# Attention and expert layer on one core: the first expert block's gate product ahead of the second block's rows, ring loads in another order, the last block's transposes ahead of the first last sum, router transpose later

## The chip, the core and the metric

One core of a Trainium2 chip runs the kernel. Its engines are TensorE (PE), VectorE (DVE), ScalarE (ACT), GpSimd (POOL) and SyncE (SP, which here only issues transfers); 16 DMA engines serve all transfers of the core. The metric is the device time of one execution in microseconds, as the median of several runs. TensorE's clock has two levels, 1.2 and 2.4 GHz; the profile's granted clock of 0.50 is the lower and 1.00 the higher.

## The reference, cut to what matters

```python
x = x + mha(layernorm(x), ctx, ctx)          # 4 batches of 256 tokens, 256 wide, 16 heads, causal
t = layernorm(x)                             # 1024 tokens
logits = t @ router_weight.T + router_bias   # 16 experts
top_val, top_idx = top_k(logits, 4)
scores = softmax(top_val) scattered to 16 columns
gate_up = einsum('th,ehd->etd', t, gate_up_proj) + gate_up_proj_bias
gate, up = min(gate_up[..., ::2], 7), clip(gate_up[..., 1::2], -7, 7)
glu = gate * sigmoid(1.702 * gate)
out = einsum('etd,edh->eth', (up + 1) * glu, down_proj) + down_proj_bias
x = x + (out * scores.T[:, :, None]).sum(0)
```

All tensors are float32. The shapes are x and ctx (4, 256, 256), gate_up_proj (16, 256, 512), down_proj (16, 256, 256).

## The kernel before, in words

The kernel has a front (attention and routing, to about 122 us), a loop over expert blocks (to about 264 us) and an end. Every engine runs a list of instructions in order, and waits on semaphores stand in those lists; what stands behind a waiting instruction on the same engine waits too.

**Front.** `steps` is one list of units (kind, batch, number) that TensorE, VectorE, ScalarE and GpSimd all walk. T transposes stacked queries and keys (four 128x128 transposes each), X forms scores by rows whose maxima VectorE takes (`row_max`, L1008), M transposes those maxima (`maxima_t`, L1487), S forms scores by columns for ScalarE's exponentials, V weighs the values, O turns the output. Batch 0 begins with T 0 to 7, X 0 to 11 and M 0; the list goes on with T 0, 1, 2 of batch 1, M 1 of batch 0, T 3, 4, 5 of batch 1, S 0 of batch 0, T 6, X 0 and 1 of batch 1, S 1, X 2 and 3, S 2, X 4 and 5, T 7, S 3, S 4, X 6 and 7, the first two V of batch 0, M 0 of batch 1, and so on. The maxima that `max_rows_t` (L1012) copies go by a small transfer of the SyncE queue (L460) into the query rows, and S 0 waits for it. Three banks of PSUM serve T, X, M, O in turn once S has begun.

The router's weights (16 x 256) are centred by VectorE (`centre_weights`, L1080, three small instructions), transposed by TensorE (`router_t`, L1668) and copied by VectorE (`small_weights`, L1074). In the kernel before, `centre_weights` stands ahead of the copy of M 0 of batch 0, `router_t` ahead of M 1 and `small_weights` with `block_tables` (L1089) after its copy. `weigh` (L1517) waits for `small_weights` at its first unit, and the SyncE queue waits for the transpose before it loads expert 4 over the router's weights (L466).

**Expert loop.** Each of 40 blocks takes 128 gathered rows, in two halves of 64 rows with an expert each. The lower half's weights are in `w_all` (all 16 experts, loaded by `load_weights`, L437), the upper half's come through a ring of three in `w_ring`: `ring_gate_up` (L509, 512 KB, waits for the product of three blocks before, the third load also for `b_rows_full`) and `ring_down` (L518, 256 KB, waits for the down product of three blocks before). The rows come by indirect gathers of GpSimd (L705, seven ahead). Per block TensorE does `x_turn` (L1754, two transposes, two blocks ahead), `gate_up` (L1766, eight matmuls), `h_turn` (L1789, two transposes), `down` (L1796, eight matmuls); VectorE and ScalarE evacuate, ScalarE does the sigmoid and the scaling, and GpSimd scatters the rows out (L711). In the kernel before, TensorE turns the rows of blocks 0 and 1 before the first product, and the SyncE queue loads experts 14 and 15 (needed from block 7, L1774) after ring block 2, once the fourth gather has landed (L531 to 533).

**End.** The scattered rows of the first 37 blocks are read back in eight reads of 512 KB (L544) as four planes for each of eight tiles. VectorE sums the planes of tiles 0 to 3, 6 and 7 (`planes_of`, L1412), TensorE those of tiles 4 and 5 (`planes_sum`, L1829). The last three blocks don't go through memory: `last_sum` (L1817) spreads them over the tokens by one-hot products, a high part (made by ScalarE) and a low part (`last_low`, L1383, by VectorE) for each of the three. `out_rows` (L1421) adds planes and sums. ScalarE copies TensorE's planes (L956), and the SyncE queue writes the output.

Of the kernel before, what the change touches and what calls it, by code (L numbers as in the profile page):

```python
# [19 lines left out]
P = 128  # L20
# [8 lines left out]
def xattn_moe(nc, x, ctx_in, w_router, b_router, w_gu, b_gu, w_dn, b_dn, score_dram, out):  # L29
# [16 lines left out]
    NB = T * TOP_K // P + E // 2  # L46
# [14 lines left out]
    with ExitStack() as es:  # L61
# [374 lines left out]
        def _(sp):  # L436
# [85 lines left out]
                             w_dn[bass.ds(expert_of_block(i), 1), :, :].rearrange("a (k p) n -> p (a k) n", p=P)  # L522
                             ).then_inc(dn_in[i % W_RING], 16)

            ring_gate_up(0)
            ring_gate_up(1)
            ring_down(0)
            ring_down(1)
            ring_gate_up(2)
            ring_down(2)  # L530
            sp.wait_ge(x_got[3], 16)  # L531
            for e in range(14, 16):
                load_weights(e, w_last)
            for i in range(W_RING, NB + 2):
                if i < NB:
                    ring_gate_up(i)
                if W_RING <= i - 2:
                    ring_down(i - 2)
            sp.wait_ge(xt_full, NB)
            for r in range(O_RING):  # L540
                sp.wait_ge(o_out[r], 16 * len(range(r, NS, O_RING)))
# [419 lines left out]
        def _(dve):  # L961
# [302 lines left out]
            for kind, b, n in steps:  # L1264
                if kind == "T" and t_use(n)[2] == 0:
                    if not by_act(n):
                        queries_out(dve, b, n)
                    if b == 0 and n == 2:
                        queries(1)
                elif kind == "X":  # L1270
                    row_max(b, n)
                    if b >= 2 and n == 5:
                        x1_rows(b - 2)
                    if b >= 2 and n == 7:
                        variance(b - 2, 1)
                elif kind == "M":
                    if b == 0 and n == 0:
                        centre_weights()
                    max_rows_t(b, n)
                    if b == 0 and n == 1:  # L1280
                        small_weights()
                        block_tables()
                elif kind == "O" and n == TB - 1:
                    if b == B - 1:
                        last_x1()
                    else:
                        attn_out(b)
                    if b == 2:
                        x1_rows(b)
                    if b >= 2:  # L1290
                        variance(b, 1)
                elif kind == "S":
                    if n == 2 and b + 2 < B:
                        queries(b + 2)
                    if n == 5 and 1 <= b < B - 1:
                        tokens(b - 1)
                elif kind == "L":
                    router_logit(b)
                    if b == 0:
                        tokens(B - 2)  # L1300
                    router_top(b)
                elif kind == "R":
                    places(b)
                    if b == 0:
                        router_scores(0)
# [89 lines left out]
            for i in range(NB):  # L1395
                gate_out(i)
                up_out(i)
                if i >= 1:
                    h_turned(i - 1)
                gated(i)  # L1400
                hidden(i)
                if i == HOTS_AT - 1:
                    last_rows()
                if HOTS_AT <= i < HOTS_AT + 2 * NT:
                    row_hots(i - HOTS_AT, i - HOTS_AT + 1)
                elif i >= HOTS_AT + 2 * NT:
                    row_hots(2 * (i - HOTS_AT) - 2 * NT, 2 * (i - HOTS_AT) - 2 * NT + 2)
            last_low(0)
            h_turned(NB - 1)
            last_low(1)  # L1410

            def planes_of(tiles):  # L1412

# [13 lines left out]
                                  ALU.add).then_inc(sum_ready, 1)  # L1427

            planes_of(slice(0, 2))
            last_low(2)  # L1430
            planes_of(slice(2, 4))
            out_rows(slice(0, 2))
            out_rows(slice(2, 4))
            for t in (6, 7):
# [5 lines left out]
        def _(pe):  # L1440
# [234 lines left out]
            for kind, b, n in steps:  # L1675
# [4 lines left out]
                elif kind == "X":  # L1680
                    row_scores(b, n)
                elif kind == "M":
                    if b == 0 and n == 1:
                        router_t()
                    maxima_t(b, n)
                elif kind == "S":
                    scores(b, n)
                elif kind == "V":
                    weigh(b, n)
                elif kind == "O":  # L1690
                    output(b, n)
                elif kind == "Y":
                    tokens_t(b)
                elif kind == "K":
                    router_logits(b, n)
                elif kind == "D":
                    fill(PVB, n)
                elif kind == "L":
                    router_logits(b, PARTS[b][1] - 1)
                elif kind == "R":  # L1700
                    ranks(b)
# [137 lines left out]
            pe.wait_ge(slot_row_ready, 1)  # L1839
            fill(2, 5)  # L1840
            x_turn(0)
            x_turn(1)
            for i in range(NB):
                if i == NS + 1:
                    down(i - 2)
# [2 lines left out]
                    down(i - 2)  # L1848
                if i >= 1:
                    h_turn(i - 1)  # L1850
                if i + 2 < NB:
                    x_turn(i + 2)
                if i == NB - 2:
                    open_tail()
            down(NB - 2)
            last_sum(0)
            h_turn(NB - 1)
            down(NB - 1)
            last_sum(1)
            last_sum(2)  # L1860
# [26 lines left out]
```

## Time and profile before

| | |
|---|---|
| time, median of 3 runs (lowest, highest) | 285.12 us (284.86, 285.96) |
| the profiled execution's own time | 285.13 us |
| its span, first to last instruction | 283.4 us |
| mean granted clock of TensorE | 0.946 |
| busy share TensorE, VectorE, ScalarE, GpSimd | 88%, 65%, 66%, 53% |
| chain that ended last | TensorE 65%, VectorE 19%, transfers 8% |

The span is what the views count from 0; the time has 1.7 us more around it. A share of busy time is a mean over three stages with different limits, so the argument is read from the stretch that each edit lies in.

### The profile page before, as it was taken

Reading aid. Unit: us, or ns where it says so; the run is one execution under the profiler, and the core shown is the slowest. Engines: PE = TensorE matmul, PEld = TensorE weight load, DVE = VectorE, ACT = ScalarE, POOL = GpSimd, SP = SyncE. Lnnn points to the kernel's source line nnn. Section 1 sums busy time; section 2 is a strip of 40 time slices with the busy share of each in tenths; the row PEclk is TensorE's granted clock in tenths of the full one; section 3 lists DMA queues with packets and bytes.
Section 4 is the critical chain, followed back from the end, with each engine's and each line's share of the span. In section 5 each row is a group of like instructions: output and inputs, shape, how many; then the busy total and the mean of one; then the engine's idle time right before and its main releaser. Section 6 shows DMA issues by size and latency. Waiting matters only on the chain.

```text
span 283.4 us, 6635 instructions
## 1 busy us (share of the span) xinstructions
PE 248.5 (88%) x1795; PEld 139.9 (49%) x1795; DVE 183.0 (65%) x499; ACT 186.2 (66%) x378; POOL 150.8 (53%) x213
## 2 busy tenths in 40 slices
PE   7796999769879945877699999999999999999884
PEld 7665657537547634442244444444444444443561
DVE  3897663894793788852546555655666666665684
ACT  2423545635456677554658888888888888888710
POOL 6881381761452697953145666666556666643000
PEclk9997589988999995797999999999999999999999
DMA  7903308607103999889978999999999999897794
GB/s 235 295 3 107 119 23 285 218 2 261 38 3 106 350 412 393 275 264 350 345 262 276 324 305 331 328 317 325 295 347 312 332 307 334 282 330 263 250 389 153
DMA packets 44579, 71.89 MB, mean 254 GB/s; under 512 B 3792, under 2 KB 26464, under 8 KB 44288
## 3 DMA queue, kind: packets, MB, share of 16 engines
q1 hardware_dynamic: 40576, 60.79, 62.5%
q0 software_dynamic: 3696, 10.43, 11.3%
q8 instruction: 16, 0.26, 0.5%
q10 hardware_dynamic: 272, 0.26, 0.3%
q14 instruction: 19, 0.16, 0.3%
HBM read 60.19 MB, written 11.21 MB: 252 GB/s over the span
## 4 chain that ended last, share of the span: by engine, by line
PE 65%; DVE 19%; DMA 8%; issue 4%; POOL 1%; SPq 1%; ACT 1%; POOLq 0%; ACTq 0%; DVEq 0%
PE ps L1779 25%; PE ps L1802 11%; DVE neg_max L1008 7%; PE ps L1793 5%; PE ps L1478 3%; PE ps L1758 3%; DMA w_all<-pair_rows 3%; PE ps L1459 3%; PE ps L1511 3%; PE ps L1484 2%; PE ps L1535 2%; DMA ctx_tok<-y_rows,slot_tok 2%; PE ps L1833 1%; DVE stats L972 1%; DMA x_tok<-in_x_dram 1%
## 5 line engine op out<-in xcount | busy, mean ns | idle before, releaser
L1779 PE MATMUL ps<-w_all,q_norm 128*64 x160 | 78.5, 613 | 2.9 <-issue 2.9
L1782 PE MATMUL ps<-w_ring,q_norm 128*64 128x512 f32 x160 | 78.5, 613 | 0.0
L711 POOL DMA_INDIRECT pair_rows<-y_ext,slot_row x37 | 42.0, 1134 | 47.7 <-ACT y_ext L919 47.7
L890 ACT ACTIVATE ps<-bias_all 64x512 f32 x80 | 47.7, 596 | 2.9 <-issue 0.9
L705 POOL DMA_INDIRECT ctx_tok<-y_rows,slot_tok x40 | 39.0, 976 | 14.0 <-issue 11.9
L615 POOL TENSOR_SCALAR_AFFINE_SELECT w_all<-w_all 128x256 f32<-128x256 f32 (+1 forms) x48 | 23.1, 499 | 40.2 <-ACT w_all L761 39.4
L1802 PE MATMUL ps<-w_all,o_t 128*64 x160 | 41.2, 380 | 1.9 <-DVE o_t L1392 1.9
L919 ACT ACTIVATE y_ext<-ps,ctx_tok 64x256 f32<-64x256 f32 x80 | 37.5, 468 | 7.0 <-PE ps L1805 2.6
L1346 DVE TENSOR_SCALAR v_aug<-ps 128x256 f32<-128x256 f32 x40 | 17.0, 425 | 37.6 <-PE ps L1782 36.8
L1805 PE MATMUL ps<-w_ring,o_t 128*64 128x256 f32 x160 | 41.2, 380 | 0.0
L761 ACT ACTIVATE w_all<-ps 128x512 f32<-128x512 f32 x48 | 25.7, 599 | 19.8 <-PE ps L1511 19.8
L1802 PEld LDWEIGHTS ps<-w_all,o_t 128*64 128x64 f32 x160 | 21.7, 137 | 29.4 <-issue 23.7
L1779 PEld LDWEIGHTS ps<-w_all,q_norm 128*64 128x64 f32 x160 | 18.9, 137 | 33.3 <-issue 33.2
L1008 DVE TENSOR_REDUCE neg_max<-ps 128x2 f32<-128x512 f32 (+1 forms) x48 | 30.5, 683 | 7.4 <-PE ps L1484 7.3
L1392 DVE COPY o_t<-ps 128x256 f32<-128x256 f32 x40 | 17.0, 424 | 19.3 <-PE ps L1793 19.3
L909 ACT ACTIVATE v_aug<-v_aug 128x256 f32<-128x256 f32 x40 | 16.7, 417 | 14.7 <-DVE v_aug L1346 14.7
L1805 PEld LDWEIGHTS ps<-w_ring,o_t 128*64 128x64 f32 x160 | 21.7, 137 | 0.0
L1478 PE MATMUL ps<-qk_t 64*128 64x256 f32 (+1 forms) x128 | 14.9, 333 | 6.6 <-DVE neg_max L1008 3.7
L1364 DVE SCALAR_TENSOR_TENSOR o_t<-v_aug 128x256 f32<-128x256 f32 x40 | 17.0, 426 | 4.0 <-issue 0.4
L1459 PE MATMUL ps<-ident,w_all 128*128 128x128 f32 x128 | 18.1, 289 | 1.6 <-POOL w_all L598 1.6
L1782 PEld LDWEIGHTS ps<-w_ring,q_norm 128*64 128x64 f32 x160 | 18.9, 137 | 0.0
L1758 PE MATMUL ps<-ident,ctx_tok 128*128 128x128 f32 x80 | 15.7, 278 | 2.8 <-DMA ctx_tok<-y_rows,slot_tok 2.8
(193 smaller groups left out, 441.0 us busy)
## 6 DMA issues: line engine op xcount, KB each, us to landing
w_ring<-_L_ffn_gate_up_proj_dram SPq DMA_DIRECT2D x40, 512.0 KB, 6.0
w_ring<-in_L_ffn_down_proj_dram SPq DMA_DIRECT2D x40, 256.0 KB, 5.5
w_all<-_L_ffn_gate_up_proj_dram SPq DMA_DIRECT2D x16, 512.0 KB, 5.0
w_all<-in_L_ffn_down_proj_dram SPq DMA_DIRECT2D x16, 256.0 KB, 5.8
pair_rows<-zeros SPq DMA_DIRECT2D x4, 1024.0 KB, 6.2
bias_all<-n_gate_up_proj_bias_dram SPq DMA_DIRECT2D x2, 2048.0 KB, 11.5
w_all<-pair_rows SPq DMA_DIRECT2D x8, 512.0 KB, 7.7
x_tok<-in_x_dram SPq DMA_DIRECT2D x4, 256.0 KB, 4.3
```

What stands on the lines that cost most here:

```text
L705: pool.indirect_dma_start(out=xg[:, i % XG, :], out_offset=None, in_=y_dram[:, :], in_offset=bass.IndirectOffsetOnAxis(ap=slot_tok[:, i:i ...
L711: pool.indirect_dma_start(out=pair_dram[:, :], out_offset=bass.IndirectOffsetOnAxis(ap=slot_row[:, i:i + 1], axis=0), in_=o_sb[:, i % O_RI ...
L761: act.activation(prob[:, u % P_RING, :], ps[:, u % ST_RING, :], ACT.Exp, scale=SC).then_inc(exp_done, 1)
L890: act.activation(ps[own, i % 2, :], bias_all[own, bass.ds(e, 1), :].rearrange("p a n -> p (a n)"), ACT.Copy).then_inc(bias_put, 1)
L919: ins = act.activation(o_sb[own, i % O_RING, :], ps[own, 6 + i % 2, 0:D], ACT.Copy, scale=xg[own, i % XG, bass.ds(e + D, 1)])
L1008: dve.tensor_reduce(neg_max[:, b % 2, t, p0 // 4, s, p0 % 4:p0 % 4 + np_], ps[:, work_bank(u), :].rearrange("p (a k) -> p a k", k=keys), A ...
L1459: tr = pe.transpose(ps[:, bank, j * P:(j + 1) * P], src[:, b % 2, t, 2 * pair:2 * pair + 2, :].bitcast(F32) .rearrange("p h c -> p (h c)") ...
L1758: tr = pe.transpose(ps[:, 2 + i % 2, k * P:(k + 1) * P], xg[:, i % XG, k * P:(k + 1) * P], ident[:, :])
L1779: pe.matmul(ps[0:R, i % 2, :], x_t[:, i % 3, k, 0:R], w_all[:, bass.ds(experts[i], 1), k * 2 * F:(k + 1) * 2 * F].rearrange("p a n -> p (a ...
L1782: mm = pe.matmul(ps[R:P, i % 2, :], x_t[:, i % 3, k, R:P], w_ring[:, i % W_RING, k * 2 * F:(k + 1) * 2 * F], start=False, stop=(k == KD - ...
L1802: pe.matmul(ps[0:R, 6 + i % 2, 0:D], hid_t[:, i % 2, f, 0:R], w_all[:, bass.ds(experts[i], 1), at:at + D].rearrange("p a n -> p (a n)"), s ...
L1805: mm = pe.matmul(ps[R:P, 6 + i % 2, 0:D], hid_t[:, i % 2, f, R:P], w_ring[:, i % W_RING, at:at + D], start=(f == 0), stop=(f == FD - 1), s ...
```

## The change

Four things are moved, and little is added. On TensorE the turn of block 1's rows goes behind block 0's gate product, with two filler products in its old place. On the SyncE queue the three first ring loads of the gate weights go ahead of the three of the down weights, and experts 14 and 15 are loaded after ring blocks 4 and 5, without the wait for the fourth gather. In the last block the turn of the hidden rows goes ahead of the first last sum, and on VectorE its evacuation ahead of the first low part, the second low part behind the planes of tiles 0 and 1 and the third behind those of tiles 2 and 3. The centring of the router's weights goes behind M 1's copy, its transposes ahead of S 2 and their copy to S 3, and five transposes of the identity stand where the router's stood.

```diff
--- before.py
+++ after.py
@@ -522,20 +522,17 @@
                              w_dn[bass.ds(expert_of_block(i), 1), :, :].rearrange("a (k p) n -> p (a k) n", p=P)
                              ).then_inc(dn_in[i % W_RING], 16)
 
-            ring_gate_up(0)
-            ring_gate_up(1)
-            ring_down(0)
-            ring_down(1)
-            ring_gate_up(2)
-            ring_down(2)
-            sp.wait_ge(x_got[3], 16)
-            for e in range(14, 16):
-                load_weights(e, w_last)
+            for i in range(W_RING):
+                ring_gate_up(i)
+            for i in range(W_RING):
+                ring_down(i)
             for i in range(W_RING, NB + 2):
                 if i < NB:
                     ring_gate_up(i)
                 if W_RING <= i - 2:
                     ring_down(i - 2)
+                if i in (4, 5):
+                    load_weights(10 + i, w_last)
             sp.wait_ge(xt_full, NB)
             for r in range(O_RING):
                 sp.wait_ge(o_out[r], 16 * len(range(r, NS, O_RING)))
@@ -1274,11 +1271,9 @@
                     if b >= 2 and n == 7:
                         variance(b - 2, 1)
                 elif kind == "M":
-                    if b == 0 and n == 0:
-                        centre_weights()
                     max_rows_t(b, n)
                     if b == 0 and n == 1:
-                        small_weights()
+                        centre_weights()
                         block_tables()
                 elif kind == "O" and n == TB - 1:
                     if b == B - 1:
@@ -1290,6 +1285,8 @@
                     if b >= 2:
                         variance(b, 1)
                 elif kind == "S":
+                    if b == 0 and n == 3:
+                        small_weights()
                     if n == 2 and b + 2 < B:
                         queries(b + 2)
                     if n == 5 and 1 <= b < B - 1:
@@ -1405,9 +1402,8 @@
                     row_hots(i - HOTS_AT, i - HOTS_AT + 1)
                 elif i >= HOTS_AT + 2 * NT:
                     row_hots(2 * (i - HOTS_AT) - 2 * NT, 2 * (i - HOTS_AT) - 2 * NT + 2)
+            h_turned(NB - 1)
             last_low(0)
-            h_turned(NB - 1)
-            last_low(1)
 
             def planes_of(tiles):
 
@@ -1427,8 +1423,9 @@
                                   ALU.add).then_inc(sum_ready, 1)
 
             planes_of(slice(0, 2))
+            last_low(1)
+            planes_of(slice(2, 4))
             last_low(2)
-            planes_of(slice(2, 4))
             out_rows(slice(0, 2))
             out_rows(slice(2, 4))
             for t in (6, 7):
@@ -1681,9 +1678,12 @@
                     row_scores(b, n)
                 elif kind == "M":
                     if b == 0 and n == 1:
-                        router_t()
+                        for _ in range(5):
+                            pe.transpose(ps[:, PVB, 0:P], ident[:, :], ident[:, :])
                     maxima_t(b, n)
                 elif kind == "S":
+                    if b == 0 and n == 2:
+                        router_t()
                     scores(b, n)
                 elif kind == "V":
                     weigh(b, n)
@@ -1839,7 +1839,7 @@
             pe.wait_ge(slot_row_ready, 1)
             fill(2, 5)
             x_turn(0)
-            x_turn(1)
+            fill(3, 2)
             for i in range(NB):
                 if i == NS + 1:
                     down(i - 2)
@@ -1848,13 +1848,15 @@
                     down(i - 2)
                 if i >= 1:
                     h_turn(i - 1)
+                if i == 0:
+                    x_turn(1)
                 if i + 2 < NB:
                     x_turn(i + 2)
                 if i == NB - 2:
                     open_tail()
             down(NB - 2)
+            h_turn(NB - 1)
             last_sum(0)
-            h_turn(NB - 1)
             down(NB - 1)
             last_sum(1)
             last_sum(2)
```

## Rows read from the trace of the kernel before

**Rows 1.** Windows: stretch, length, busy per engine (instructions), granted clock, DMA share, GB/s.
```profile
22.20:42.53 20.33, 18.29 (x134) 12.20 (x134) 13.16 (x34) 9.45 (x18) 9.17 (x16) 0.66 0.27 87
...
24.50:38.10 13.60, 13.09 (x77) 8.77 (x79) 7.58 (x21) 7.75 (x15) 6.02 (x10) 0.50 0.35 117
...
58.70:60.70 2.00, 0.00 (x0) 0.00 (x0) 2.00 (x6) 0.00 (x0) 1.28 (x4) 1.00 0.00 0
...
62.05:65.40 3.35, 3.21 (x28) 1.52 (x25) 2.90 (x6) 1.24 (x3) 1.35 (x2) 0.50 0.48 164
...
130.00:140.00 10.00, 9.10 (x42) 3.06 (x38) 5.20 (x14) 6.62 (x13) 0.94 (x1) 0.83 1.01 343
...
139.10:142.00 2.90, 0.00 (x1) 0.00 (x1) 1.00 (x3) 2.14 (x5) 1.18 (x2) 1.00 1.06 403
...
160.00:240.00 80.00, 80.00 (x486) 35.57 (x484) 49.04 (x133) 70.62 (x146) 51.20 (x49) 1.00 0.96 321
```
**Rows 2.** Timeline, front: start, length, engine, line, operation [idle before <- releaser].
```profile
19.70 1.47 PE L1459 MATMUL ps<-ident,w_all 128*128 128x128 f32 x12
...
23.13 0.29 PE L1672 MATMUL ps<-ident,w_all 16*128 16x16 f32 x2 [1.96 <-DVE w_all L1087]
...
51.04 1.29 DVE L1008 TENSOR_REDUCE neg_max<-ps 128x2 f32<-128x512 f32 x2 [0.30 <-PE ps L1484]
```
**Rows 3.** Chain that ended last, front: start, length, what.
```profile
22.21 0.32 DVE columns L1083
...
23.07 0.33 DVE w_all L1017
...
24.25 1.69 DMA qk_t<-w_all
...
41.23 1.30 DVE neg_max L1008 x2
```
**Rows 4.** The warm-up's line: matmul lengths in ns, minimum/median/maximum.
```profile
L1666 PE MATMUL ps<-ident x36: 272/421/475, 1.6 to 8.3; 128*128 128x128 f32 x36
```
**Rows 5.** Timeline of TensorE at the start of the expert loop.
```profile
126.67 0.44 PE L1758 MATMUL ps<-ident,ctx_tok 128*128 128x128 f32 x2 [0.86 <-DMA ctx_tok<-y_rows,slot_tok]
...
129.07 0.44 PE L1758 MATMUL ps<-ident,ctx_tok 128*128 128x128 f32 x2 [1.96 <-DMA ctx_tok<-y_rows,slot_tok]
...
142.00 0.64 PE L1779 MATMUL ps<-w_all,q_norm 128*64 x1 [2.90 <-issue]
```
**Rows 6.** Chain: block 3's first down product, and the fourth read's issue.
```profile
143.94 0.20 PE ps L1802
...
265.52 0.43 SPq L544
```
**Rows 7.** Timeline of the SyncE queue (SPq): issues at the loop's start.
```profile
132.19 0.38 SPq L438 DMA_DIRECT2D w_all<-_L_ffn_gate_up_proj_dram  x1
...
134.87 3.91 SPq L514 DMA_DIRECT2D w_ring<-_L_ffn_gate_up_proj_dram  x3
```
**Rows 8.** Landings, last number us from issue: issued 125.00, 132.19, 134.87, 265.52.
```profile
ctx_tok<-y_rows,slot_tok POOLq DMA_INDIRECT x1, 6.0
...
w_all<-_L_ffn_gate_up_proj_dram SPq DMA_DIRECT2D x1, 512.0 KB, 4.0
...
w_ring<-_L_ffn_gate_up_proj_dram SPq DMA_DIRECT2D x1, 512.0 KB, 6.9
...
w_all<-pair_rows SPq DMA_DIRECT2D x1, 512.0 KB, 7.3
```
**Rows 9.** Timeline of VectorE and TensorE in the last stretch.
```profile
273.35 1.22 DVE L1416 TENSOR_TENSOR w_all<-w_all 128x1024 f32<-128x1024 f32 x1
...
274.24 1.12 PE L1824 MATMUL ps<-last_lo,row_hot_c 128*128 128x256 f32 x8
...
274.60 0.69 DVE L1418 TENSOR_TENSOR w_all<-w_all 128x512 f32<-128x512 f32 x1
...
275.55 3.67 PE L1833 MATMUL ps<-w_all,ident 128*128 128x512 f32 x8 [0.19 <-DMA w_all<-pair_rows]
```

## The prediction

> **What bounds the kernel now.** I read the page's chain first (part 4: TensorE carries two thirds of it, VectorE a fifth, transfers under a tenth), then the windows by stage [rows 1], then the timeline where TensorE stands idle, then the transfers' landings. The four edits lie in three places, so three stretches matter.
>
> Front, batch 0's row maxima up to batch 1's: the chain runs through VectorE until 22.21, where the last row maximum of batch 0 ends, through three small centring instructions (22.21 to 23.07), the copy of the maxima (to 23.40), their transfer (landed 25.94) and from there through TensorE alone until VectorE reads the last maxima of batch 1, which end at 42.53 [rows 1, 3]. TensorE had stood idle 1.96 us for the router weights [rows 2]; its granted clock then reads 0.50 (1.2 GHz) from 24.5 to 38.1, and TensorE is busy 13.09 of those 13.60 us [rows 1]. So the half clock is what bounds that stretch; VectorE is busy 13.16 of 20.33 us.
>
> Start of the expert loop: TensorE has turned the first rows by 127.11, then waits 1.96 us for the second gather, although the first product needs only the first [rows 5]. Block 3's product waits 2.90 us more [rows 5]. Its ring load was issued at 134.87, behind two experts' weights issued from 132.19, and took 6.9 us to land, at 141.8 [rows 7, 8]. From there to 264 TensorE does not wait: 486 matmuls in 80.0 us, 20 to a block, are 3.29 us a block, with the DMA engines at a share of 0.96 [rows 1].
>
> End: the planes read back land, TensorE's plane sum starts 0.19 us after it could at best [rows 9], and ScalarE's copy and an output transfer follow. TensorE's last sum ends only 0.2 us before the planes are there: there is next to no slack.
>
> **The front edit.** Centring (0.86 us) goes behind both copies of the maxima, so the first copy ends at 22.54, and the rows land 2.54 us after it as before: 25.1 instead of 25.94. VectorE's total stays; T1.4's copy keeps its place, about 25.2. On TensorE the two router transposes leave the place where they waited; five transposes of the identity take it. Twelve transposes at full clock take 1.47 us [rows 2], so five take 0.6, inside the wait for the last row maximum. After them TensorE idles some 0.5 us, turns maxima and stacks (0.4 + 1.5), idles about 1.0 until the rows land. The router transposes and their copy (0.3 and 0.2 us) now fall between batch 0's third and fourth score steps; the SyncE queue's wait for them, ahead of expert 4's load, stands behind batch 1's first maxima, which come later, so nothing queues on it. The first value product waits for the copy; VectorE reaches it about 1 us before.
>
> What this gives hangs on the clock. If it stays at 1.0, the stretch is VectorE's: 13.16 us of work [rows 1], six pairs of row maxima each with 0.30 us until TensorE refills a bank, as at full clock later [rows 2], 0.4 for the first scores: 22.2 + 13.2 + 1.8 + 0.4 = 37.6 against 42.53, so **-4.9**. If it falls all the same, the gain is the 0.86 us of the earlier rows, -0.9 at most. I take -4.9: the longest idle in that place shrinks from 1.96 to about 1.0, and the work between holds it. That transposes alone hold the clock is seen in the warm-up, 36 of them and nothing else: the slowest take 475 ns, the median 421, the fastest 272, so the clock rose among them [rows 4].
> The Trainium skill (TensorE: Matmul & The Clock Gate, "Part 4: PE-mode transpose") says that a transpose doesn't count as busy for the gate in the same way and full clock doesn't engage for it. By that rule the dummies hold nothing, and the time would be that of the first rival, 281.7. The trace disagrees, by the warm-up's 475 and 272 ns.
>
> **The start of the loop.** The second turn goes behind the first product; two filler products stand ahead of it (the run of five of that kind before the first turn takes 1.25 us, so 0.5), and ScalarE's evacuation of the first rows (0.4) hides all but 0.1. Product 0 starts at 127.6 instead of 129.5. A product takes 1.94 us at full clock (142.00 to 143.94 [rows 5, 6]): to 129.55. Turn 1 (0.44, its rows are there at 129.0) to 130.0. Turn 2 waits for the third gather, 125.00 + 6.0 = 131.0 [rows 8]: this is the wait that takes the removed one's place, 1.0 us, and product 1 is queued behind it. Product 1 runs 131.5 to 133.45; two turns, 0.6; product 2 at 134.05; block 3's product 3.3 later, at 137.4. ScalarE meets turn 1's evacuation, then its table load, before the first sigmoid, but the hidden rows are wanted only at 133.45, and are done by about 133.1.
> The ring: with the first three product loads ahead of the down loads, load 2 comes about 2 us sooner, loads 0 and 1 of the down weights some 2 us later and still well ahead of 136. Load 3 no longer stands behind experts 14 and 15. It takes the place in the queue that expert 14's first load had, which landed at 132.19 + 4.0 = 136.2 [rows 7, 8]: ahead of 137.4. So product 3 gains 142.0 - 137.4 = **-4.6**.
> The 1.57 MB of experts 14 and 15 now go in among loads 4 to 6. From 136.2 to the landing of product load 6 the queue holds four ring pieces (0.52 three times, 0.26), those 1.57 MB, and three gathers with row writes (0.27 each): 4.2 MB. At the 343 GB/s of 130 to 140 [rows 1] this is 12.3 us, landing 148.5, while product 6 is due at 137.4 + 9.9 = 147.3: a stall of 1.2. At the 403 GB/s seen while TensorE stood idle (139.1 to 142.0) there is none; at worst, with the loop's engines at 0.96 already, all 1.57 MB is paid, 4.6 us. I take **+1.2**, by the row of the same mix; ends 0 and 4.6.
>
> **The last block.** Turning the last hidden rows ahead of the first of the three last sums lets the last down product, and with it the third part's high half, come about 0.8 us sooner. But VectorE's last low half now stands behind the sum of planes 2 and 3, which waits for the fourth read: issued 265.52, landing 7.3 later, 272.8 [rows 6, 8]. That sum takes 1.22 and 0.69 us (273.35 to 275.29 with its gap [rows 9]), so from about 272.9 to 274.85, and the low half 0.43 more: 275.3. Before, it was ready at 273.44. TensorE's last eight products (1.12 us, 274.24 before) wait for it, and the plane sum waits behind them: 275.3 + 1.1 = 276.4 instead of 275.55, **+0.9**, all on the end. If the fourth read were earlier by 0.9, it would cost nothing; if TensorE's 1.9 us idle there lowered the clock, the plane sum's 3.67 us could cost up to 3.7 more.
>
> **Sum.** The profiled run took 285.13 (span 283.4 and 1.73 around it), 0.01 above the median of 285.12. 285.13 - 4.9 - 4.6 + 1.2 + 0.9 = **277.7**. What is gained ahead of 122 carries: between 42.5 and 122 the chain has no transfer in it, and the loads there are triggered by the work. A second low stretch, 62.05 to 65.40, follows 2.0 us of idle TensorE [rows 1]; it may go or stay, worth up to half of it, -1.7, which I leave to the range.
>
> **Rivals.**
> Clock falls in the front all the same (0.2). For: the idle of 1.0 us and a stretch of nothing but transposes; two idles of 2 us brought falls. Against: the warm-up, and an idle of 2.90 us at 139.1 after which the clock stayed at 1.0 [rows 1]. Then -0.9 in place of -4.9: 281.7.
> The loads of experts 14 and 15 are paid in full (0.1): the share of 0.96 speaks for it, the 403 GB/s against it. 277.7 + 3.4 = 281.1.
> All of it goes well (0.08): no stall, the second low stretch gone, 274.8 or a little less.
> It doesn't do what it says (0.04): the front at half clock and the loads paid in full together, 285.1, no change.
> Slower (0.03): the clock falls in more places than before. Place: batches 1 to 3, where VectorE's row maxima and residual sums leave TensorE idle 2 us (58.7 to 60.7), and the last sums. Price: a stretch like that of the front costs 4.0 us (4.9 less 0.9). Before has one of that length ahead of the routing; it decides from the third, with the front's own: 281.7 + 4.0 + 4.0 = 289.7. For: which idle brings a fall is not fixed (2.90 us brought none). Against: the shifted batches keep their idles' lengths.
> The forecast itself has 0.55.
>
> **Range and chances.** The low end is 274.0: no stall, the second low stretch gone, most of the last block's 0.9 gone too. The high end is 282.0, which takes in both rivals near 281. About 0.5% is what a measurement of this kernel can tell from no change, so 283.7 and 286.5 are the bounds: faster 0.93, same 0.04, slower 0.03.
>
> **What would show it.** Right: granted clock 1.0 between 24 and 38 and batch 1's maxima done near 37.6; product 0 starting about 2 us before turn 1's place in the old order; no wait ahead of product 3; a wait of about 1 us near product 6; last low half behind the planes and a plane sum that starts about 1 us after its planes have landed. Wrong: a half clock in the front; a wait at product 3 to 7 above 2 us in total; a plane sum that starts with its planes.

## The result and the profile after

The changed kernel takes 282.57 us (median of 26 runs, 279.68 to 285.86), the kernel before beside it 284.39 (26 runs, 281.62 to 287.91): a ratio of 0.9934, 95% interval 0.9904 to 0.9964, or 1.8 us faster. The forecast was 277.7, 7.4 below the profiled execution, with a range up to 282.0. The profiled execution of the changed kernel took 281.35, with a span of 279.2 and 2.15 around it. The ratios leave out executions more than 1.5% above the fastest of their kernel; since the kernel before scattered from 281 to 289 us, the difference in us of the means over all executions taken side by side stands beside each as "means" (here -2.1).

Windows of the changed kernel, with the columns of [rows 1]: the front, the second low stretch, and the loop from 142 to 151.

```profile
22.23:38.91 16.68, 13.24 (x134) 8.81 (x134) 13.50 (x34) 9.32 (x18) 9.22 (x16) 1.00 0.34 111
...
57.00:64.25 7.25, 7.10 (x48) 4.93 (x49) 4.29 (x12) 2.28 (x4) 1.93 (x3) 0.53 0.44 148
...
142.00:151.00 9.00, 8.07 (x46) 3.20 (x44) 4.76 (x13) 7.00 (x15) 4.75 (x5) 1.00 1.06 384
```

Beside the first of [rows 1], the stretch between the two batches' row maxima shrank from 20.33 to 16.68 us, and the granted clock in it rose from 0.66 to 1.00. That looks like the forecast, but it is chance: the experiments show that the kernel before can take 17.07 us there and the changed kernel 18.00.

TensorE's timeline at the loop's start, to be read beside [rows 5]:

```profile
124.32 0.44 PE L1758 MATMUL ps<-ident,ctx_tok 128*128 128x128 f32 x2 [0.64 <-DMA ctx_tok<-y_rows,slot_tok]
...
125.42 0.64 PE L1779 MATMUL ps<-w_all,q_norm 128*64 x1 [0.23 <-ACT q_norm L900]
...
127.29 0.44 PE L1758 MATMUL ps<-ident,ctx_tok 128*128 128x128 f32 x2
129.03 0.44 PE L1758 MATMUL ps<-ident,ctx_tok 128*128 128x128 f32 x2 [1.30 <-DMA ctx_tok<-y_rows,slot_tok]
...
135.17 0.64 PE L1779 MATMUL ps<-w_all,q_norm 128*64 x1
...
148.01 0.42 PE L1802 MATMUL ps<-w_all,o_t 128*64 x1 [0.79 <-issue]
```

The second turn (127.29) follows the first product without a wait, the third (129.03) waits 1.30 us for its gather, and block 3's product (135.17) waits for nothing. A small stall comes at 147.2 to 148.0, ahead of the down product of block 4.

The timeline of the last stretch, to be read beside [rows 9]:

```profile
267.82 1.23 DVE L1412 TENSOR_TENSOR w_all<-w_all 128x1024 f32<-128x1024 f32 x1 [1.65 <-DMA w_all<-pair_rows]
...
269.80 0.42 DVE L1383 TENSOR_TENSOR last_lo<-y_ext,last_hi 128x256 fp32r<-128x256 f32 x1
270.28 1.02 PEld L1824 LDWEIGHTS ps<-last_lo,row_hot_c 128*128 128x128 f32 x8 [2.10 <-DVE last_lo L1383]
270.28 1.22 PE L1824 MATMUL ps<-last_lo,row_hot_c 128*128 128x256 f32 x8 [1.90 <-DVE last_lo L1383]
...
271.34 3.59 PE L1833 MATMUL ps<-w_all,ident 128*128 128x512 f32 x8
```

VectorE waits 1.65 us for the fourth read, the third low part comes behind it, and TensorE idles 1.90. The last read that the plane sum waits for is the sixth, issued at 261.11; its landing row ends with the us from issue to landing:

```profile
w_all<-pair_rows SPq DMA_DIRECT2D x1, 512.0 KB, 9.2
```

So its planes had landed at 270.3. The plane sum starts 1.07 us behind them, where the kernel before started it 0.14 behind (275.41 to 275.55).

### The profile page after: what moved, and what is told of

It is laid out like the page before. It is cut to its first block, busy times and chain, and to the rows that moved or that the text cites. A ratio compares the mean times of both kernels' runs of the same rounds, so it can differ in the third digit from the quotient of the medians.

```text
span 279.2 us, 6648 instructions
## 1 busy us (share of the span) xinstructions
PE 245.2 (88%) x1802; PEld 138.2 (50%) x1802; DVE 183.2 (66%) x499; ACT 186.2 (67%) x378; POOL 150.7 (54%) x213
## 4 chain that ended last, share of the span: by engine, by line
PE 63%; DVE 21%; DMA 8%; issue 4%; POOL 1%; ACT 1%; SPq 1%; POOLq 0%; ACTq 0%; DVEq 0%
PE ps L1779 24%; PE ps L1802 11%; DVE neg_max L1005 8%; PE ps L1793 5%; PE ps L1475 3%; PE ps L1758 3%; PE ps L1456 3%; DMA w_all<-pair_rows 3%; DMA ctx_tok<-y_rows,slot_tok 2%; PE ps L1508 2%; PE ps L1532 2%; PE ps L1481 2%; PE ps L1543 1%; DVE stats L969 1%; DMA x_tok<-in_x_dram 1%
## 5 line engine op out<-in xcount | busy, mean ns | idle before, releaser
L1779 PE MATMUL ps<-w_all,q_norm 128*64 x160 | 77.1, 604 | 0.4 <-ACT q_norm L900 0.2
L1782 PE MATMUL ps<-w_ring,q_norm 128*64 128x512 f32 x160 | 77.2, 605 | 0.0
L1475 PE MATMUL ps<-qk_t 64*128 64x256 f32 (+1 forms) x128 | 13.8, 312 | 7.7 <-DVE neg_max L1005 4.9
L1456 PE MATMUL ps<-ident,w_all 128*128 128x128 f32 x128 | 17.6, 284 | 2.3 <-POOL w_all L595 2.3
L900 ACT ACTIVATE q_norm<-ps 128x256 f32<-128x256 f32 x40 | 15.3, 382 | 4.0 <-PE ps L1758 3.1
```

What stands on the lines that cost most here:

```text
L1456: tr = pe.transpose(ps[:, bank, j * P:(j + 1) * P], src[:, b % 2, t, 2 * pair:2 * pair + 2, :].bitcast(F32) .rearrange("p h c -> p (h c)") ...
L1779: pe.matmul(ps[0:R, i % 2, :], x_t[:, i % 3, k, 0:R], w_all[:, bass.ds(experts[i], 1), k * 2 * F:(k + 1) * 2 * F].rearrange("p a n -> p (a ...
L1782: mm = pe.matmul(ps[R:P, i % 2, :], x_t[:, i % 3, k, R:P], w_ring[:, i % W_RING, k * 2 * F:(k + 1) * 2 * F], start=False, stop=(k == KD - ...
```

## The experiments

**The kernel before again, twice.** The same kernel, unchanged.

> The kernel before, unchanged, looked at once more. Theory A (whether the front's idle TensorE brings the half clock differs from execution to execution, so the profile of before showed one of two cases): granted clock 1.0 over most of 24 to 38 in at least one of the two looks, batch 1's row maxima then done near 39.5 instead of 42.5, time 282 to 283. Theory B (the half clock is there in every execution of before, and the changed kernel gives the front's gain back later): 0.50 from about 24.5 to 38 again, maxima done at 42.5, time near 285.

> The same kernel, a second look. Theory A: its low-clock stretches lie elsewhere than in the first look or in the profile shown, and the time differs by 1.5 us or more from at least one of the two. Theory B: the same stretches at the same places within 0.5 us, time within 0.5 us.

They took 283.61 and 281.63 us. The windows of the second, and the line of granted clock (tenths, 40 slices of the span) of the profile before and of the second of these:

```profile
22.25:39.32 17.07, 13.14 (x133) 8.79 (x134) 13.36 (x33) 9.42 (x18) 9.35 (x16) 1.00 0.33 105
```
```profile
PEclk9997589988999995797999999999999999999999
```
```profile
PEclk9999999999999975795999999999999999999999
```

Same instructions, the same idle of 1.96 us ahead of the router's transposes, and no low stretch between 22 and 39 (the second profile has one in the routing, from 101.6, as every profile of the kernel before has): 17.07 us instead of 20.33. The half clock on which the first term of the sum rests belongs to an execution, not to the kernel.

**The front's edit alone.**

```diff
-                    if b == 0 and n == 0:
-                        centre_weights()
                     max_rows_t(b, n)
                     if b == 0 and n == 1:
-                        small_weights()
+                        centre_weights()
...
-                        router_t()
+                        for _ in range(5):
+                            pe.transpose(ps[:, PVB, 0:P], ident[:, :], ident[:, :])
...
```

> Only the router's edits: centring behind both copies, transposes and their copy later, five transposes of the identity. Theory A: the front itself runs at clock 1.0 and batch 1's maxima are done near 38.9 in the profile, but in the median the gain is small, 0.9 to 1.5 us, since part of the executions of before have no half clock there; executions of both kernels spread over 4 us. Theory B: 3.6 us at batch 1's maxima in every execution, of which the longer half clock at 57 to 64 takes back 1.6: 2.0 us in the median.

Ratio 0.9993 (0.9953 to 1.0034), means -0.3. Its windows:

```profile
22.22:40.09 17.87, 15.39 (x133) 10.68 (x134) 13.15 (x34) 9.44 (x18) 9.20 (x16) 0.81 0.33 104
27.25:34.25 7.00, 6.89 (x43) 5.04 (x44) 4.66 (x10) 4.10 (x8) 3.23 (x7) 0.51 0.42 139
```

With the dummies (the five transposes of the identity) in place the clock fell all the same, at 27.25. The edit is worth nothing that these 12 executions can tell, with a standard deviation of 1.6 us.

**The loop's edit alone, and each half of it.** The first has both the ring's order and TensorE's; the second TensorE's only, the third the ring's only.

```diff
-            x_turn(1)
+            fill(3, 2)
...
+                if i == 0:
+                    x_turn(1)
```
```diff
...
-            sp.wait_ge(x_got[3], 16)
-            for e in range(14, 16):
-                load_weights(e, w_last)
...
+                if i in (4, 5):
+                    load_weights(10 + i, w_last)
```

> Only the start of the expert loop: first product ahead of the second turn, ring loads in the new order, experts 14 and 15 behind ring blocks 4 and 5. Theory A (the loop is the whole gain, the front gives next to nothing in the median): ratio about 0.991, -2.7 us; in the profile the wait of 2.9 to 3.2 us ahead of block 3's product is gone, product 3 starts 15.7 us after the tokens of the slots are known instead of 20, and 1 to 1.3 us of waits stand near block 6 or 7. Theory B (each edit gives what the forecast said, -3.4 here, and the front's gain is lost by an interplay of the three): -3.4 us here, and loop and front together -7 or more.

> Only TensorE's order at the loop's start (second turn behind the first product, filler products); the queue of transfers as before. If what is late at block 3 is its ring load behind experts 14 and 15: product 0 starts 1.7 to 2 us sooner, and product 3 still waits, now about 4.5 us, for a load that lands 0 to 1 us sooner: 0 to -1 us, ratio 0.996 to 1.000. If TensorE's own order sets the block: -1.9 us or more.

> Only the transfers' order (ring loads by need, experts 14 and 15 behind ring blocks 4 and 5); TensorE as before. If the late load was the cause: the wait of about 3 us ahead of product 3 goes, -2.5 to -3 us, ratio 0.990; what is left to the whole loop edit (-4.4) is the 1.9 us of the second turn. If both edits are needed together, each alone gives under 1 us.

Both halves: 0.9844 (0.9794 to 0.9893), means -2.3. TensorE's order only: 1.0036 (0.9980 to 1.0092), means +0.2. The ring's only: 0.9971 (0.9920 to 1.0022), means -3.4; here ratio and means disagree (the medians are 281.60 and 285.50), and the trace decides. TensorE and the SyncE queue with TensorE's order only:

```profile
128.95 0.44 PE L1758 MATMUL ps<-ident,ctx_tok 128*128 128x128 f32 x2 [1.65 <-DMA ctx_tok<-y_rows,slot_tok]
132.42 0.64 PE L1779 MATMUL ps<-w_all,q_norm 128*64 x1 [0.58 <-DMA w_ring<-_L_ffn_gate_up_proj_dram]
138.86 1.11 PE L1779 MATMUL ps<-w_all,q_norm 128*64 x1 [3.06 <-issue]
```
```profile
129.90 0.38 SPq L438 DMA_DIRECT2D w_all<-_L_ffn_gate_up_proj_dram  x1
...
132.61 2.86 SPq L514 DMA_DIRECT2D w_ring<-_L_ffn_gate_up_proj_dram  x3
```
And with the ring's order only:
```profile
126.32 0.44 PE L1755 MATMUL ps<-ident,ctx_tok 128*128 128x128 f32 x2 [1.66 <-DMA ctx_tok<-y_rows,slot_tok]
...
134.84 0.64 PE L1776 MATMUL ps<-w_all,q_norm 128*64 x1
```
```profile
129.38 2.75 SPq L514 DMA_DIRECT2D w_ring<-_L_ffn_gate_up_proj_dram  x2
132.17 0.47 SPq L438 DMA_DIRECT2D w_all<-_L_ffn_gate_up_proj_dram  x1
```

Where load 3 still stands behind experts 14 and 15 (132.61 behind 129.90), the early first product only makes the wait for it begin earlier: 3.06 us instead of 2.90, and product 3 runs its first matmul in 1.11 us instead of 0.64, at half clock. Where load 3 goes first, the 1.66 us wait for the second gather stays and product 3 waits for nothing. From the end of VectorE's `slot_tok` instruction (119.36 and 119.31) to product 3 it is 19.50 us with TensorE's order only and 15.53 with the ring's only, against 20.20 before and 15.65 with the whole change. So the late ring load was the cause, and TensorE's order adds nothing to it. Which part of the ring's edit makes the load earlier, its place ahead of the experts or the wait that is gone, no run took apart.

**The last block's edit alone, and its transposes alone.** The second moves only the turn of the last hidden rows and its evacuation; the low parts keep their old places.

```diff
+            h_turned(NB - 1)
             last_low(0)
-            h_turned(NB - 1)
...
+            h_turn(NB - 1)
             last_sum(0)
-            h_turn(NB - 1)
```

> Only the last block's edits: hidden rows turned ahead of the first last sum, the second and third low parts behind the planes. Theory A and B alike: the third low part waits for the fourth read and two plane sums, the plane sum on TensorE starts about 1.3 us after its planes have landed, +0.9 to +1.4 us, slower by 0.3 to 0.5 per cent. A rival: the earlier high parts make up for it, 0 to -0.3 us.

> The kernel before with the last hidden rows turned and evacuated ahead of the first last sum, but all low parts in their old places ahead of the planes that they stood before. If the loss of the last block comes from the third low part behind the planes of tiles 2 and 3: none is left, ratio 1.000, the plane sum starts as its planes land. If it comes from the turn itself: +0.3 per cent as in tail_only.

The whole edit: 1.0033 (0.9988 to 1.0079), means +1.5. The transposes alone: 0.9971 (0.9937 to 1.0006), means -0.5. The last stretch with the whole edit alone:

```profile
271.25 1.23 DVE L1415 TENSOR_TENSOR w_all<-w_all 128x1024 f32<-128x1024 f32 x1 [0.18 <-DMA w_all<-pair_rows]
...
273.72 1.22 PE L1824 MATMUL ps<-last_lo,row_hot_c 128*128 128x256 f32 x8 [0.42 <-DVE last_lo L1386]
...
275.06 3.67 PE L1833 MATMUL ps<-w_all,ident 128*128 128x512 f32 x8
```

Here the fourth read came almost when VectorE was ready (0.18), and the plane sum started 0.14 us behind its planes. So how much the edit costs within the span hangs on when that read lands; in five profiles of kernels with the whole change or the whole change and a filler the plane sum starts 1.04 to 1.07 behind its planes, 0.9 more than the 0.14 of before. But the time outside of the span is 2.13 to 2.24 us in each of the 82 executions with the moved low parts, and 1.68 to 1.88 in every other execution: 0.4 more. Why is open.

**Front and loop without the last block's edit, and the changed kernel again.** The first and the third kernel below are the same: the front's and the loop's hunks shown above, and nothing of the last block's. The second adds filler products to it where TensorE stood idle in the front and the routing:

```diff
+                    if b == 0 and n == 0:
+                        pe.wait_ge(ffn_consts, 9)
+                        fill(PVB, 5)
                     scores(b, n)
...
+                    if b < 2 and n == 1:
+                        fill(PVB, 4)
...
+            fill(3, 6)
```

> Front and loop edits, the last block as before. Theory A: about as loop_only, -2.7 to -3.2 us, ratio 0.989 to 0.991. Theory B: -7 to -8 us, since the last block then takes nothing back.

> As no_tail, with filler products on TensorE in the places where it idles 1.4 us or more ahead of the loop: before batch 0's first scores (5), behind the maxima of batches 2 and 3 (8 narrow ones), behind the output turns of batches 0 and 1 (4), before the ranks and turns of the routing (three times 6). Each stands in an idle that is longer than itself. Theory A: no low-clock stretch is left ahead of 120, the executions lie closer together than 4 us, and the median gains 1.5 to 3 us over no_tail: this is what chance takes from both kernels. Rival: the clock is not the reason of the spread; the same spread, and a time that is equal or longer by the fillers.

> Front and loop edits once more, beside the whole change. If the parts add up: 0.9 us (0.3 per cent) below the whole change, ratio 0.984 to 0.986. If the earlier 0.9846 was the draw of six executions: 0.988 or above.

> The changed kernel, unchanged, on the chip of the three runs beside it. If the parts add up (loop -4.4, front 0, last block +0.9): ratio 0.987 to 0.989. If the last block costs more behind the two other edits than alone: 0.992 to 0.994, and the plane sum starts 1.5 us or more after its planes have landed.

Without the last block's edit 0.9846 (0.9807 to 0.9885) and, on another occasion, 0.9858 (0.9783 to 0.9933); means -3.9 and -5.5. With fillers 0.9826 (0.9787 to 0.9865), means -4.4, 0.6 below the same kernel without them where 1.5 to 3 was expected; low stretches are left ahead of 120 (105.2 to 108.7, and from 115.5). The changed kernel again 0.9944 (0.9899 to 0.9988), means -2.7. So leaving out the last block's edit is worth 2.4 (ratios, whose intervals overlap) to 2.8 us (means) beside the changed kernel of the same occasion, more than the 1.3 that the trace shows (0.9 in the span, 0.4 outside).

With fillers, TensorE's idle ahead of batch 0's first scores is 0.35 us instead of 1.44, and the stretch between the maxima is at full clock:

```profile
25.46 0.50 PE L1508 MATMUL ps<-qk_t 64*128 64x256 f32 x4 [0.35 <-DMA qk_t<-w_all]
```
```profile
22.20:38.86 16.66, 14.16 (x138) 9.27 (x139) 13.49 (x33) 9.32 (x18) 9.25 (x16) 1.00 0.36 110
```

**What in the last block costs it.** The changed kernel with the low parts back in their old places; then the changed kernel with six fillers ahead of the last low part's sum, where TensorE idles; then this one and the changed kernel side by side.

```diff
             last_low(0)
+            last_low(1)
...
             planes_of(slice(0, 2))
-            last_low(1)
-            planes_of(slice(2, 4))
             last_low(2)
+            planes_of(slice(2, 4))
```
```diff
+                    if k == LAST - 1 and part == 1:
+                        fill(4, 6)
```

> The changed kernel, with VectorE's low parts back in the old order (low 1 ahead of the sum of planes 0 and 1, low 2 ahead of that of planes 2 and 3); the last transposes stay ahead of the first sum. Theory A (the low part's place costs it all): plane sum 0.1 us behind the landing of its planes instead of 1.0, and the ratio of the kernel without the last block's edit, 0.984 to 0.987. Theory B (the early transposes cost part of it): 0.989 to 0.992, though the plane sum starts with its planes.

> The changed kernel with six filler products on TensorE ahead of the last low part's sum, where it stood idle for 1.90 us. Theory A (the last block costs 2.4 us in company because the plane sum runs at half clock in some executions after that idle): 1 to 1.5 us below the changed kernel, ratio 0.988 to 0.991. Theory B (the cost is the low part's place on VectorE and 0.43 us outside of the span, not the clock): as the changed kernel, ratio 0.993 to 0.996.

> The changed kernel, unchanged, beside the next kernel on one chip. Theory A (half clock in the plane sum of some executions): its mean lies 1 to 1.5 us above that of the kernel with fillers ahead of the last low part's sum. Theory B (only the low part's place and the time outside of the span): no more than 0.5 us apart. In both the profile shows the plane sum about 1.0 us behind the landing of its planes and 2.2 us outside of the span; batch 1's maxima at 38.8 to 39.1 if the front's clock stays at 1.0, at 41 or later if not.

> The changed kernel with six filler products ahead of the last low part's sum, as in the run before. Theory A: mean 1 to 1.5 us below the changed kernel's of the same call. Theory B: within 0.5 us of it.

Low parts back: 0.9834 (0.9766 to 0.9902), means -4.1. With fillers 0.9891 (0.9822 to 0.9960), means -3.2, with no changed kernel beside it. Side by side, the changed kernel 0.9972 (0.9924 to 1.0020), with fillers 0.9966 (0.9928 to 1.0005), means -2.0 and -1.8: no difference that 12 executions each can tell. In all six profiles with the moved low parts the plane sum takes 3.59 to 3.67 us, as before, so a half clock after that idle is not seen in any. The last stretch with the low parts back:

```profile
270.39 0.43 DVE L1383 TENSOR_TENSOR last_lo<-y_ext,last_hi 128x256 fp32r<-128x256 f32 x1 [0.93 <-ACT last_hi L921]
...
273.47 3.67 PE L1833 MATMUL ps<-w_all,ident 128*128 128x512 f32 x8 [0.73 <-DMA w_all<-pair_rows]
```

TensorE waits for the planes again (0.73), and the time outside of the span is 1.8. The low parts' places cost it, the early transposes nothing that shows. The means with their scatter (6 to 12 executions of 0.8 to 2.3 us standard deviation each) put the cost at 0.9 to 2.8 us; 1.3 lies within.

This kernel's profile fell on an execution with a low front, 283.19 us, while four of its six runs took 278.6 to 280.8. TensorE's timeline ahead of batch 1's first scores and the window behind, of this kernel, then of the changed one:

```profile
26.80 0.51 PE L1508 MATMUL ps<-qk_t 64*128 64x256 f32 x4 [1.42 <-DMA qk_t<-w_all]
```
```profile
28.00:38.50 10.50, 10.17 (x69) 6.89 (x74) 6.52 (x12) 6.18 (x12) 6.40 (x10) 0.51 0.31 114
```
```profile
25.51 0.50 PE L1508 MATMUL ps<-qk_t 64*128 64x256 f32 x4 [1.44 <-DMA qk_t<-w_all]
```
```profile
28.00:38.50 10.50, 9.06 (x102) 5.71 (x98) 8.37 (x16) 6.72 (x13) 8.29 (x14) 1.00 0.24 79
```

The lists of instructions are the same up to here, and so is the idle (1.42 and 1.44 us). One execution lost the clock for 10 us, the other did not.

**Fillers alone, and all together.** The kernel before with fillers on TensorE only (those of the diff with the fillers above, and in place of the first group ten transposes ahead of the router's); then front, loop, fillers and the early transposes, the low parts in their old places.

```diff
+                        for _ in range(10):
+                            pe.transpose(ps[:, PVB, P:2 * P], ident[:, :], ident[:, :])
                         router_t()
```

> The kernel before, with filler products on TensorE alone, in places where it stands idle: ten transposes of the identity ahead of the router's two, eight 256-column products behind the first stack of maxima of batches 2 and 3, four behind the last scores of batches 0 and 1, and three groups of six in the routing. Theory A (chance of the clock): what the kernel before loses in the front is a half clock that comes in some executions and not in others; with the fillers it comes less often, so the median is 1 to 2.5 us lower (0.991 to 0.997) and the times spread less; batch 1's maxima end by 39.5 in the profile. Theory B (the clock is no part of the spread): ratio 0.999 to 1.004, spread as before.

> The front's and the loop's edits, the fillers on TensorE, and of the last block's edit only the early transposes (low parts in the old order). Theory A: as the same kernel without the early transposes or 0.3 us better, ratio 0.979 to 0.984 (278.8 to 280.2). Theory B (early transposes cost): 0.985 to 0.988.

Fillers alone: 0.9974 (0.9918 to 1.0029), means -0.6; the spread stays (280.61 to 286.18). Its profile has no low stretch between 22 and 39, but one at 59.6, one at 107.4, and one at the loop's start:

```profile
22.24:39.30 17.06, 13.19 (x134) 8.79 (x134) 13.38 (x33) 9.42 (x18) 9.34 (x16) 1.00 0.30 106
...
127.75:131.50 3.75, 3.75 (x12) 0.98 (x10) 1.42 (x4) 2.21 (x4) 0.51 (x1) 0.55 1.02 362
```

All together: 0.9879 (0.9806 to 0.9951), means -4.3, not apart from the kernels without the last block's edit. So fillers are not shown to pay, and a theory that the clock's chance explains the whole scatter of the kernel before is not borne out either: with a mean clock of 0.974 instead of 0.954 its executions scattered as much (1.8 and 2.1 us standard deviation). A part goes with the clock: over the 109 executions of the kernel before that ran beside the experiments, the time falls as the mean granted clock rises (correlation -0.77), and a straight line through them brings the scatter from 2.1 to 1.3 us. What the rest is stays open.

## Why the prediction was wrong, step by step

**The front's -4.9 is the step that failed**, in three ways.
First, the 42.53 that it was counted from: it is the end of batch 1's maxima in one execution with the half clock. Of eight profiles with the old order of the front and no fillers, two have the half clock from 24 to 38 (20.3 us between the maxima), one has a short one (17.6), five have none (17.05 to 17.07). The forecast subtracted a loss that only some executions have.
Second, the dummies. That "the work between holds it" is refuted: five of nine profiles with the new order and no fillers have a low stretch of 7 to 10 us between the two batches' maxima (17.9 to 19.2 us), four have none (16.67 to 16.92). Over all of them the stretch is 17.93 us on the average with the old order and 17.81 with the new. The idle that was to shrink from 1.96 to about 1.0 measured 1.42 to 1.48 in eight of the nine and 1.68 in the ninth. The warm-up's rows showed a clock that rose during transposes; they do not show that five transposes keep it, and I read them for both. What the rival said, that the clock falls all the same, is what happened in those five; its 281.7 is the nearest of the forecast's numbers.
The Trainium skill (TensorE: Matmul & The Clock Gate, "Part 4: PE-mode transpose") had said that transposes don't count as busy in the same way. The falls agree with it, though the idle of 1.4 us that follows the dummies, the maxima and the stacks may as well be the cause. The two profiles with fillers in that idle (16.66 and 16.79 us) keep the clock behind the same dummies; two are too few to tell, as four of nine keep it without.
Third, the size. Where the clock stays at 1.0 in both, the edit brings 17.06 to 16.68, -0.4; where it is low in both, some 20.3 to 19.2, -1.1. The end of the stretch was put at 37.6 and came at 38.91. VectorE's idle in it was put at 1.8 + 0.4; it is 16.68 - 13.50 = 3.2, of which these two rows of the changed kernel were not in the sum:

```profile
26.63 0.69 DVE L420 CAST qk_t<-ps 128x512 fp32r<-128x512 f32 x1 [0.69 <-PE ps L1456]
...
33.84 1.29 DVE L1005 TENSOR_REDUCE neg_max<-ps 128x4 f32<-128x512 f32 x2 [1.04 <-PE ps L1481]
```

VectorE waits 0.69 for the turned queries, and 1.04 ahead of the fourth pair of maxima.

**The loop's -4.6 + 1.2 was right.** From the end of VectorE's `slot_tok` (121.80 before, 119.52 after) to block 3's product it is 20.20 us before and 15.65 after, -4.55. To the start of the last matmul of the last gate product it is 141.8 and 138.5, -3.3: 1.25 of it is given back on the way, against the +1.2 forecast for the loads of experts 14 and 15. It is given back where they are loaded: from product 5 to 6 and from 6 to 7 it takes 3.48 and 4.44 us, and 3.32 in the blocks right behind and in the same two of the kernel before. The predicted waits are there: turn 2 waits 1.30 (forecast 1.0), product 3 none. Over eight profiles with the old order of ring loads and twelve with the new, the second distance is 142.6 and 138.7 on the average, -3.9. The cause was split as in the sum only in part: the ring's order brings all of it, while TensorE's was costed as if it had a share. One thing was not foreseen: each of the eight profiles with the old ring order has a half clock somewhere between 125 and 145, none of the twelve with the new.

**The last block's +0.9 was right within the span**: 1.07 less 0.14, 0.93, with the mechanism as told (fourth read, planes 2 and 3, third low part, last sums, plane sum), also the 1.9 us idle. The half clock feared in the plane sum did not come (3.59 us of it, 3.67 before). The 0.4 us outside of the span was missed.

**The other rivals.** The loads of experts 14 and 15 were not paid in full (1.25 of 4.6). The clock did not fall in more places than before; at the loop's start it fell in fewer. The second low stretch, left to the range, did not go: in the changed kernel's profile it took 7.25 us instead of 3.35, and the way from batch 1's maxima to the end of `slot_tok` 80.6 instead of 79.3, so 1.3 of the front's gain in this pair of profiles was lost again.

**The sum again**, from the profiles' averages: -0.1 for the front, -3.9 for the loop, +0.9 and +0.4 for the last block, -2.7, against measured differences of the means of -2.1, -2.7 and -2.0. The base counts too: the profiled execution's 285.13 lay 0.7 above the median of the 26 runs, three of which are the three that the forecast started from.

## What to carry to other kernels

A stretch at half clock in one profile is a price only once a second profile of the same kernel shows it too; take two or three before you subtract it from a time. Look for the transfer that the first stalled product waits for and put it ahead of what nobody wants yet: that was worth 3 us here, while an engine that starts earlier in front of the same late load only waits longer. And a small instruction moved behind one that waits for memory takes over that wait: front and loop without the last block's low parts, at 0.985 of the kernel before, beat both kernels.

## What the runs showed of the hardware

The length of TensorE's idle in the front does not by itself tell whether the clock falls: behind the same 1.42 to 1.44 us it fell in one execution and stayed in another, and behind 1.96 us likewise (it fell in three profiles and stayed in five). What decides it stays open. A low front costs 3.3 us in the old order (20.3 against 17.06) and 2.5 in the new (19.2 against 16.68).
The Trainium skill (TensorE: Matmul & The Clock Gate, "Part 1: The HAM clock gate (the "warmup" mystery)") calls the warm-up at a kernel's start variable from run to run. The traces agree: the same 36 transposes end at 7.06 to 8.55 us. They show such a variation in the middle of a kernel as well, as above.
Behind the warm-up it looks more regular. The two rows are of the kernel with the low parts back and of the changed kernel: the first matmuls of batch 0.

```profile
10.25 2.14 PE L1456 MATMUL ps<-ident,w_all 128*128 128x128 f32 x13 [3.19 <-POOL w_all L595]
```
```profile
10.16 2.05 PE L1456 MATMUL ps<-ident,w_all 128*128 128x128 f32 x17 [2.28 <-POOL w_all L595]
```

In three profiles this idle is 3.06, 3.06 and 3.19 us, and in all three the clock is low from 11 to 14.75 and batch 0's row maxima end at 23.4 to 23.5; in the other seventeen it is 1.52 to 2.79, the clock stays, and they end at 22.1 to 22.3. The warm-up of the first row ends at 7.06 and that of the second at 7.88, with the same transposes: the first matmuls behind it start at 10.04 to 10.25 in every profile, so the sooner it is done, the longer the idle behind it. In those three profiles batch 0's row maxima came 1.2 us later.
